# A cross-attention and mixture-of-experts kernel on one core: the first batch's copies in parts, x in four further loads, the gate on ScalarE, and new places in the order

## The chip, the core and the metric

The kernel runs as one program on one core of a Trainium2 chip. Its engines work side by side, each on its own stream in order: TensorE (PE) multiplies matrices, VectorE (DVE), ScalarE (ACT) and GpSimd (Pool) work on rows of 128 partitions, and SyncE (SP) issues copies. ACT and Pool issue copies too. An engine waits on semaphores that others raise. The metric is the device time of one execution in microseconds (us); the median of three runs of the kernel before is 853.96 us (852.0 to 855.2).

## What is computed

32 batches of 100 queries (x, 256 wide) attend to 361 keys of a context in 16 heads of 16; then every row goes through the best two of eight experts.

```python
q = decoded @ Wq.T + bq; k = encoded @ Wk.T + bk; v = encoded @ Wv.T + bv   # 16 heads of 16
attn = jax.nn.softmax(jnp.einsum('bhqd,bhkd->bhqk', q, k), axis=-1)
z = jnp.einsum('bhqk,bhkd->bhqd', attn, v).reshape(B, Sq, D)
return layernorm(z + decoded) * gamma + beta
...
z = _layernorm(x, ln_g, ln_b)
probs = jax.nn.softmax(jnp.einsum('bth,he->bte', z, rW) + rb, axis=-1)
topv, topi = jax.lax.top_k(probs, TOP_K)                 # two of eight, weights w normed to 1
hid = jax.nn.gelu(jnp.einsum('bth,ehf->btef', z, W1) + b1, approximate=False)
outs = jnp.einsum('btef,efh->bteh', hid, W2) + b2
return x + jnp.sum(outs * w[..., None], axis=2)
...
x = x + xattn(ctx_1024, _layernorm(x), ...)
x = x + ffn(_layernorm(x), ...)
```

## The kernel before

**Attention.** Each batch goes through the engines once. `drow` is the normed x of a batch (ACT L1096); PE transposes it (L842), ACT copies that to `dt_s` (L1062), and PE makes q (L850), k in two halves (L832) and v in three thirds (L863). The scores are made in bf16 with nearly float accuracy: q and k are split in three parts each, high, middle and low. ACT makes the high part (`q_part` L1068, `k_part` L1079) and a rest against the full value (L1072, L1083); Pool subtracts (`q_rest` L772, `k_rest` L765); ACT rounds that to the middle part (L1088, L1092); Pool makes the low part (L749, L768). Six pairs of parts are multiplied, and for that six copies put the parts of k into the k stack (L629; its name in the trace is stack_x) and six those of q into the q stack (L623), 16 heads each. PE then makes rows of scores (`s_row` L877), DVE their maxima (`negmax` L1332), and those are split in parts, too (`m_rows`, `m_part` L1207), and copied into the q stack (L613) so that the second product (`s_t` L896) comes out with its maximum taken off. ACT takes the exponential (`p_t` L1155), DVE masks (L1337), PE multiplies by v (`zt` L908). z is written out and read back in another shape (`zscr`, `z_in`, L616, L610); Pool adds it to td (`u` L777), makes the deviation of the norm (`rstd` L780), adds `xb` (L755), and makes the second norm's deviation (`rstd` L758, `nb` L760, `gain` L761), from which ACT makes `zf_s` (L1109), the input of the experts.

**Experts.** PE transposes zf_s (L923) and makes the router's logits (L932). Routing turns them into lists: softmax and choice of two (DVE L295 to L322), counts and places for each expert (L341 to L427), lanes that say which row goes where (L432, L439, L1390), and PE's picks (L947) that gather the lanes. 57 tiles of 128 rows follow, each of one expert. Batches 0 to 19 are routed first and fill 24 tiles; batches 20 to 31 fill the rest. A tile is gathered by Pool (L688, an indirect copy), transposed by PE (L955), scaled by ACT (L1133, L1134), multiplied by W1 (`up`, L967; DVE brings the weight into place as `v_aug`, L1427), put through gelu (ACT L1141), multiplied by W2 (L978). DVE adds the bias (L1438) and multiplies by the gate (L1440), and Pool scatters the result into the output with an add (L703).

**What sets the order.** Code is written once for an iteration of 12 slots (`NG`). Tables give each step a place: in iteration i, step `name` of engine `e` runs at slot `PLACE[e][name] % 12` for batch i + offset, one less for each 12 in the place. `START` holds other places for batch 0, `TAIL` for batches from `TAIL_FROM` on, `ROUTE_PLACE` those of the routing and `TILE_PLACE` those of the early tiles, as 12 i + slot. `due` and `moment` look them up while the code is laid out; there is no choice at run time. Iterations -3 to 2 are written out (`pipeline` with `first=1`, or more for some engines), the middle ones run in a loop.

**x and its norm.** `X_LOADS` are four pieces of x; ACT and SP load the first two (batches 0 to 3, 4 to 11), Pool the others of 10 batches each (L669). DVE sums each batch (`x_sums`), makes variances (`x_variance_step`), Pool takes the root (L665) for the batches of one `X_PARTS` at a time, DVE makes the offset.

**The start.** ACT issues batch 0's six copies into the q stack itself, once the low part is there:

```python
if isinstance(turn, int) and (i, s) == (-3, 4):
    act.wait_ge(pad_written, 3)
    act.wait_ge(q_low_ready, 1)
    for g, p in enumerate(QPART):
        act.dma_start(q_stack[...], q_part[...]).then_inc(q_stacked[0], 16)
```

## Time and profile before

| | |
|---|---|
| median of three runs | 853.96 us (852.0 to 855.2) |
| the profiled execution | 848.4 us, of which 846.7 us are the span of the trace |
| TensorE busy | 752.9 us (89%) |
| VectorE busy | 655.0 us (77%) |
| ScalarE busy | 534.6 us (63%) |
| GpSimd busy | 553.3 us (65%) |
| mean granted clock of TensorE | 0.952 of full speed |
| chain that ended last, by engine | PE 74%, DVE 12%, DMA 4%, issue 4%, POOL 3% |

A busy share says little by itself, since the kernel has stages: a start up to some 40 us, a steady loop over batches up to 505 us, a stretch in which the last batches, the routing and the first tiles overlap up to 690 us, and tiles alone after that. The views of the trace are cut to these stages. A view of waits or a timeline gives in brackets how long an engine had idled before an instruction and whose event ended that.

### The profile page before, as it was taken

What the parts mean: (1) busy time and instruction counts of PE and PEld (TensorE: products, weight loads), DVE (VectorE), ACT (ScalarE), POOL (GpSimd) and SP (SyncE); (2) the same over time, 40 slices, a digit from 0 to 9 for tenths busy, and PEclk for the clock granted to TensorE, in tenths of its full rate; (3) what the DMA queues carried; (4) which work ended last, traced back from release to release, by engine and by line L of the source; (5) the groups of instructions that cost most, each with busy time, mean ns of one, the idle gap of its engine ahead of it and who ended that gap; (6) DMA issues with size and microseconds to landing.
All of it is one profiled execution on the core that took longest, in us unless ns stands there. A gap on an engine that the chain in (4) does not pass through costs nothing.

```text
span 846.7 us, 26238 instructions
## 1 busy us (share of the span) xinstructions
PE 752.9 (89%) x8056; PEld 587.9 (69%) x8057; DVE 655.0 (77%) x1827; ACT 534.6 (63%) x1412; POOL 553.3 (65%) x610
## 2 busy tenths in 40 slices
PE   3489999999999999999999997655797798999994
PEld 2356777777777777777777775444686697999994
DVE  7398998998998998998989997993457865555562
ACT  2246787888888888888878885443363354554551
POOL 5424877777778777777778685333655466676773
PEclk9999999999999999999999999755899899999998
DMA  8765576676676676776776766611243233443441
GB/s 208 140 156 120 123 167 151 158 179 155 157 180 152 155 180 140 178 162 149 174 163 152 188 138 168 205 19 52 43 71 44 46 58 65 68 69 51 66 65 18
DMA packets 152791, 104.43 MB, mean 123 GB/s; under 512 B 68656, under 2 KB 147852, under 8 KB 152608
## 3 DMA queue, kind: packets, MB, share of 16 engines
q1 hardware_dynamic: 132598, 77.03, 40.0%
q0 software_dynamic: 11776, 16.15, 11.5%
q10 hardware_dynamic: 8362, 10.57, 4.3%
q8 instruction: 28, 0.46, 0.2%
q14 instruction: 27, 0.22, 0.1%
HBM read 36.65 MB, written 17.33 MB: 64 GB/s over the span
## 4 chain that ended last, share of the span: by engine, by line
PE 74%; DVE 12%; DMA 4%; issue 4%; POOL 3%; ACT 1%; DVEq 1%; ACTq 1%; POOLq 0%; SPq 0%
PE pj L863 10%; PE s_row L967 10%; PE pj L832 9%; PE s_row L877 9%; PE zt L908 9%; PE s_t L896 9%; PE pj L978 5%; PE zt L978 4%; DVE negmax L1332 3%; PE pj L850 3%; DMA q_stack<-q_part 1%; PE tr L916 1%; PE pj L955 1%; PE tr L932 1%; DVE p_t L1337 1%
## 5 line engine op out<-in xcount | busy, mean ns | idle before, releaser
L1332 DVE TENSOR_REDUCE negmax<-s_row 100x1 f32<-100x361 f32 x512 | 251.3, 523 | 30.3 <-PE s_row L877 23.9
L1155 ACT ACTIVATE p_t<-s_t 128x400 f32<-128x400 f32 x384 | 188.6, 501 | 56.4 <-PE s_t L896 50.1
L877 PE MATMUL s_row<-stack_x,q_stack 125*128 125x361 bf16 x512 | 132.3, 320 | 12.2 <-DVE negmax L1332 5.3
L703 POOL DMA_INDIRECT out_x<-index_space,idx_s x57 | 93.2, 1634 | 72.3 <-DVE index_space L1440 35.9
L896 PE MATMUL s_t<-q_stack,stack_x 128*128 128x100 bf16 x1536 | 128.8, 212 | 9.3 <-ACT p_t L1155 8.6
L896 PEld LDWEIGHTS s_t<-q_stack,stack_x 128*128 128x128 bf16 x1536 | 93.4, 99 | 55.4 <-issue 23.1
L967 PE MATMUL s_row<-w_qkv,v_aug 128*128 128x128 f32 x912 | 118.2, 285 | 12.7 <-DVE v_aug L1427 12.6
L967 PEld LDWEIGHTS s_row<-w_qkv,v_aug 128*128 128x128 f32 x912 | 111.9, 200 | 15.8 <-DVE v_aug L1427 14.4
L1337 DVE TENSOR_SCALAR p_t<-p_t 128x1200 f32<-128x1200 f32 x128 | 102.3, 799 | 6.8 <-ACT p_t L1155 5.6
L863 PE MATMUL pj<-w_qkv,ct 128*128 128x256 f32 x384 | 106.4, 400 | 0.2 <-ACT k_rest L1083 0.2
L1141 ACT ACTIVATE w_qkv<-s_row,b_k 128x128 f32<-128x128 f32 x228 | 65.0, 368 | 63.7 <-PE s_row L967 63.6
L832 PE MATMUL pj<-ct,w_qkv 128*128 128x361 f32 x256 | 94.9, 494 | 10.3 <-DMA bk_s<-in_bk 9.2
L908 PE MATMUL zt<-p_t,v_aug 128*32 128x100 f32 (+1 forms) x3072 | 97.6, 260 | 1.6 <-DVE p_t L1337 1.0
L908 PEld LDWEIGHTS zt<-p_t,v_aug 128*32 128x32 f32 (+1 forms) x3072 | 67.9, 113 | 28.8 <-issue 24.7
L688 POOL DMA_INDIRECT q_part<-zf_d,idx_g x57 | 64.0, 1123 | 22.8 <-issue 15.4
L877 PEld LDWEIGHTS s_row<-stack_x,q_stack 125*128 125x128 bf16 x512 | 47.8, 101 | 43.2 <-DVE negmax L1332 26.8
L863 PEld LDWEIGHTS pj<-w_qkv,ct 128*128 128x128 f32 x384 | 66.9, 193 | 6.2 <-issue 0.3
L777 POOL TENSOR_TENSOR u<-z_in,td 100x256 f32<-100x256 f32 x32 | 47.5, 1483 | 27.2 <-DMA z_in<-zscr 27.2
L832 PEld LDWEIGHTS pj<-ct,w_qkv 128*128 128x128 f32 x256 | 45.5, 196 | 27.2 <-issue 10.4
L780 POOL TENSOR_TENSOR rstd<-var,half 100x1 f32<-100x1 f32 x32 | 33.1, 1035 | 43.5 <-DVE var L1372 43.5
L1427 DVE TENSOR_SCALAR v_aug<-w_s 128x1024 f32 x57 | 40.7, 714 | 26.7 <-issue 22.2
L1133 ACT ACTIVATE w_qkv<-pj,lnb_c,lng_c 128x128 f32<-128x128 f32 x57 | 26.0, 456 | 53.3 <-PE pj L955 53.3
(233 smaller groups left out, 1431.9 us busy)
## 6 DMA issues: line engine op xcount, KB each, us to landing
stack_x<-k_part SPq DMA_DIRECT2D x192, 192.0 KB, 3.8
q_stack<-q_part SPq DMA_DIRECT2D x186, 64.0 KB, 2.0
ct<-in_ctx_t SPq DMA_DIRECT2D x32, 361.0 KB, 4.9
stack_x<-in_w ACTq DMA_DIRECT2D x8, 512.0 KB, 6.4
w_s<-in_w ACTq DMA_DIRECT2D x14, 256.0 KB, 3.1
zscr<-zn SPq DMA_DIRECT2D x32, 100.0 KB
z_in<-zscr SPq DMA_DIRECT2D x32, 100.0 KB
zf_d<-zf_s SPq DMA_DIRECT2D x32, 100.0 KB
```

Source lines behind the costliest of these rows:

```text
L703: pool.indirect_dma_start(out_rows[0:n], bass.IndirectOffsetOnAxis(idx_s[:, k.slot:k.slot + 1], 0), ys[:, k.slot, :], None, bounds_check=n ...
L832: last = nc.tensor.matmul(pj[1][:, 0:KEYS], wk_s[:, c, t * 128:t * 128 + 128], ct[:, a.slot, c, 0:KEYS], start=(c == 0), stop=(c == 1))
L863: last = nc.tensor.matmul(bank[:, kt % 2 * D:kt % 2 * D + D], ct[:, b.slot, c, kt * 128:kt * 128 + 128], wv_s[:, c, :], start=(c == 0), st ...
L877: nc.tensor.matmul(s_row[h % 2][:, 0:KEYS], q_stack[0:MROW, b.slot, h, :], k_stack[0:MROW, b.slot, h, 0:KEYS], start=True, stop=True).then ...
L896: last = nc.tensor.matmul(s_t[g % 2][:, j * Q:j * Q + Q], k_stack[:, b.slot, h, kt * 128:kt * 128 + 128], q_stack[:, b.slot, h, 0:Q], star ...
L908: last = nc.tensor.matmul(zt[32 * j:32 * j + 32, quad * Q:quad * Q + Q], v_aug[0:n, b.slot, kt * H + 4 * quad + j, :], p_t[0:n, quad % 2, ...
L967: last = nc.tensor.matmul(p_h[k.slot][:, j * 128:j * 128 + 128], w1_k[k.slot][:, c * HF + j * 128:c * HF + j * 128 + 128], zgt[:, k.slot, ...
L978: last = nc.tensor.matmul(p_y[k.slot][:, 0:D], hidt[:, k.slot, c * 128:c * 128 + 128], w2_s[:, bass.ds(e, 1), c, :].rearrange("p e f -> p ...
L1141: nc.scalar.activation(hidt[:, k.slot, j * 128:j * 128 + 128], p_h[k.slot][:, j * 128:j * 128 + 128], ACT.Gelu, bias=b1_k[:, k.slot, j:j + ...
L1155: nc.scalar.activation(p_t[:, quad % 2, kt, :], s_t[g % 2][:, 0:4 * Q], ACT.Exp).then_inc(exp_done, 1)
L1332: v.tensor_reduce(negmax[:, b.slot, h:h + 1], s_row[h % 2][0:Q, 0:KEYS], AXIS.X, ALU.max, negate=True).then_inc(max_done, 1)
L1337: v.tensor_scalar(p_t[:, quad % 2], p_t[:, quad % 2], 0.0, None, ALU.max).then_inc(p_ready, 1)
```

## The change

1. Batch 0's copies into both stacks are issued by SP in a new function, `first_stacks`, part by part as each is ready: k high (three copies), q high (three), k middle (two), q middle (two), k low, q low. The issue on ACT and SP's former loop for batch 0's k stack are gone.
2. x comes in six pieces. The first two are as before; batches 12 to 21, 22 to 24, 25 to 28 and 29 to 31 are loaded by ACT at four slots of iterations -2 to 1, no longer by Pool. The sums on DVE are spread over iterations -1 to 3, and the norm's steps go by four parts instead of three.
3. The multiplication by the gate moves from DVE to ACT (`gated`), one tile behind, between the scaling of the tile after next and the gelu of the next.
4. `TAIL` has a table for each of the batches 29, 30 and 31, and `ROUTE_PLACE` and `TILE_PLACE` have other numbers. In the old list tile k has place 393 + 2k.
5. The constants of the routing (`route_c`) are loaded by SP at iteration 27 instead of 2.
6. The places of the steady loop are others, on all five engines, and so are `START`'s.

```diff
-X_LOADS = [slice(0, FIRST), slice(FIRST, 12), slice(12, 22), slice(22, B)]
-TAIL_FROM = B - 2
+X_LOADS = [slice(0, FIRST), slice(FIRST, 12), slice(12, 22), slice(22, 25), slice(25, 29), slice(29, B)]
+X_LOAD_AT = {(-2, 10): 2, (0, 0): 3, (0, 6): 4, (1, 0): 5}
+TAIL_FROM = B - 3
...
+                def first_stacks():
+                    for part, (q_made, k_made, q_count, k_count) in enumerate(((qh_ready, kh_ready, 2, 2), (qm_ready, km_ready, 1, 1), (q_low_ready, k_low_ready, 1, 1))):
+                        sp.wait_ge(k_made, k_count)
+                        for g, p in enumerate(PROD):
+                            if p == part:
+                                sp.dma_start(k_stack[...], k_part[:, 0, p]...).then_inc(k_stacked[0], 16)
+                        sp.wait_ge(q_made, q_count)
+                        for g, p in enumerate(QPART):
+                            if p == part:
+                                sp.dma_start(q_stack[...], q_part[:, 0, p]...).then_inc(q_stacked[0], 16)
...
-                for k in (2, 3):
-                    pool.dma_start(x_all[:, X_LOADS[k], :], x.rearrange("b q d -> q b d")[:, X_LOADS[k], :]).then_inc(x_loaded[k], 16)
...
+                def gated(k):
+                    act.wait_ge(y_biased, k.index + 1)
+                    act.wait_ge(gate_ready, 2 * k.index + 2)
+                    nc.scalar.activation(ys[:, k.slot], ys[:, k.slot], ACT.Copy, scale=gate[:, k.ring:k.ring + 1]).then_inc(y_ready, 1)
+
                 def tile_step(k):
                     if not k.known or k.index + 2 < NT:
                         affine(k.later(2))
+                    if not k.known or k.index >= 1:
+                        gated(k.later(-1))
                     if not k.known or k.index + 1 < NT:
                         gelu(k.later(1))
...
+                        if isinstance(turn, int) and (i, s) in X_LOAD_AT:
+                            k = X_LOAD_AT[i, s]
+                            act.dma_start(x_all[:, X_LOADS[k], :], xv[:, X_LOADS[k], :]).then_inc(x_loaded[k], 16)
...
-                        if isinstance(turn, int) and (i, s) == (-3, 4):
-                            act.wait_ge(pad_written, 3)
-                            act.wait_ge(q_low_ready, 1)
-                            for g, p in enumerate(QPART):
-                                act.dma_start(q_stack[...], q_part[:, 0, p]...).then_inc(q_stacked[0], 16)
...
-                    dve.wait_ge(y_biased, k.index + 1)
-                    v.tensor_scalar(ys[:, k.slot], ys[:, k.slot], gate[:, k.ring:k.ring + 1], None, ALU.mult).then_inc(y_ready, 1)
...
-POOL_PLACE = {"u": 2, "k_low": 13, "rstd": 3, "y": 4, "q_low": 10, "rstd2": 13, ...
+POOL_PLACE = {"u": 1, "k_low": 15, "rstd": 3, "y": 6, "q_low": 12, "rstd2": 12, ...
-TILE_PLACE = [393 + 2 * k for k in range(NF)]
+TILE_PLACE = [393, 393, 395, 396, 397, 400, 404, 407, 407, 409, 411, 413, 416, 416, 418, 419, 420, 421, 423, 427, 431, 431, 432, 434]
```

SP at the start, before: behind the last load of x (in_x) stand the six k copies of batch 0, then the q and k copies of batch 1.

```order
L588 DMA stack_x<-in_x 100x8x256
L629 DMA stack_x<-k_part 16x8x768 x6
L623 DMA q_stack<-q_part 16x8x256 x6
L629 DMA stack_x<-k_part 16x8x768 x6
L593 DMA row_c<-in_gamma 100x256
L593 DMA row_c<-in_beta 100x256
L594 DMA b_s<-in_b 128x32
L606 DMA ct<-in_ctx_t 128x2x361
```

The same place after the change:

```order
L591 DMA stack_x<-in_x 100x8x256
L599 DMA stack_x<-k_part 16x8x768 x3
L604 DMA q_stack<-q_part 16x8x256 x3
L599 DMA stack_x<-k_part 16x8x768 x2
L604 DMA q_stack<-q_part 16x8x256 x2
L599 DMA stack_x<-k_part 16x8x768
L604 DMA q_stack<-q_part 16x8x256
L611 DMA row_c<-in_gamma 100x256
L611 DMA row_c<-in_beta 100x256
L612 DMA b_s<-in_b 128x32
L645 DMA q_stack<-q_part 16x8x256 x6
L653 DMA stack_x<-k_part 16x8x768 x6
```

Twelve copies in six groups, k and q by turns, now stand where six of k stood; the gamma and beta rows come ahead of batch 1's copies.

Pool at the first gathers (q_part from zf_d), before: in front of them the sum y of batch 29, behind them the deviation, the offset and the gain of batch 30's second norm (var, nb, gain).

```order
L752 TENSOR_TENSOR y<-y,row_c 100x256
L755 TENSOR_TENSOR y<-y,xb 100x256
L688 DMA q_part<-zf_d,idx_g 128x258 x4
L758 TENSOR_TENSOR rstd<-var,half 100x2
L760 TENSOR_TENSOR nb<-nmean,rstd 100x2
L761 TENSOR_TENSOR gain<-rstd,unit 100x1
L688 DMA q_part<-zf_d,idx_g 128x258
L777 TENSOR_TENSOR u<-z_in,td 100x256
L688 DMA q_part<-zf_d,idx_g 128x258
```

After the change:

```order
L776 TENSOR_TENSOR y<-y,xb 100x256
L764 TENSOR_TENSOR xb<-stack_x,row_c 100x256
L779 TENSOR_TENSOR rstd<-var,half 100x2
L781 TENSOR_TENSOR nb<-nmean,rstd 100x2
L782 TENSOR_TENSOR gain<-rstd,unit 100x1
L706 DMA q_part<-zf_d,idx_g 128x258 x6
L719 REGISTER_ALU
L721 DMA out_x<-index_space,idx_s 2000x256
L798 TENSOR_TENSOR u<-z_in,td 100x256
```

The deviation, offset and gain of batch 30 stand ahead of the gathers, and six gathers follow each other.

Pool in the steady loop, before: one batch's parts (q_part and k_part are the low parts, m_rows is that of the maxima).

```order
L772 TENSOR_TENSOR q_rest<-q_rest,q_part 128x200
L746 TENSOR_TENSOR m_rest<-negmax,m_rows 100x16
L749 TENSOR_TENSOR q_part<-q_rest,q_part 128x2x100
L740 TENSOR_TENSOR m_rows<-m_rest,m_rows 100x16
L765 TENSOR_TENSOR k_rest<-k_rest,k_part 128x722
L758 TENSOR_TENSOR rstd<-var,half 100x2
L760 TENSOR_TENSOR nb<-nmean,rstd 100x2
L761 TENSOR_TENSOR gain<-rstd,unit 100x1
L768 TENSOR_TENSOR k_part<-k_rest,k_part 128x2x361
L777 TENSOR_TENSOR u<-z_in,td 100x256
```

After the change:

```order
L793 TENSOR_TENSOR q_rest<-q_rest,q_part 128x200
L767 TENSOR_TENSOR m_rest<-negmax,m_rows 100x16
L761 TENSOR_TENSOR m_rows<-m_rest,m_rows 100x16
L685 TENSOR_TENSOR rstd<-ln,half 100x10
L770 TENSOR_TENSOR q_part<-q_rest,q_part 128x2x100
L779 TENSOR_TENSOR rstd<-var,half 100x2
L781 TENSOR_TENSOR nb<-nmean,rstd 100x2
L782 TENSOR_TENSOR gain<-rstd,unit 100x1
L786 TENSOR_TENSOR k_rest<-k_rest,k_part 128x722
L798 TENSOR_TENSOR u<-z_in,td 100x256
L789 TENSOR_TENSOR k_part<-k_rest,k_part 128x2x361
```

The maxima's low part stands ahead of q's, the second norm's deviation ahead of k_rest, and u between k_rest and k's low part instead of behind that. (The rstd of ten columns, from ln, is the root for one part of x and stands in this iteration alone.)

DVE beside the late routing, before: a piece of the lanes (stack_x from stats), then a tile step, with the index idx_s, the bias (two index_space) and the weight v_aug.

```order
L432 TENSOR_TENSOR stack_x<-stats,v_raw 100x528
L439 TENSOR_TENSOR stack_x<-stack_x,stats 100x16x33
L1390 TENSOR_TENSOR stack_x<-stats,v_raw 100x1536
L1433 TENSOR_LOAD te_i
L1433 ISA x2
L1435 TENSOR_SCALAR idx_s<-index_space 128x1
L1438 ISA
L1438 TENSOR_TENSOR index_space<-zt,ct 128x256
L1440 TENSOR_SCALAR index_space<-index_space,gate 128x256
L1425 TENSOR_LOAD te_i
L1425 ISA x2
L1427 ISA
```

After the change, at the lanes:

```order
L435 TENSOR_TENSOR stack_x<-stats,v_raw 100x528
L442 TENSOR_TENSOR stack_x<-stack_x,stats 100x16x33
L435 TENSOR_TENSOR stack_x<-stats,v_raw 100x528
L442 TENSOR_TENSOR stack_x<-stack_x,stats 100x16x33
L1461 TENSOR_LOAD te_i
L1461 ISA x2
L1463 TENSOR_SCALAR idx_s<-index_space 128x1
L1466 ISA
L1466 TENSOR_TENSOR index_space<-pj,ct 128x256
L1453 TENSOR_LOAD te_i
L1453 ISA x2
L1455 ISA
```

The tile step has no second operation on index_space any more, the gate's; the pieces of the lanes stand in other groups between the steps. On PE sixteen up products (L967) stand ahead of the last picks before the change, and twenty after it.

## Rows read from the trace of the kernel before

**Rows 1.** Windows by stage: span, us, busy us by engine, PEclk
```profile
20.00:40.00 20.00, 7.70 (x30) 5.48 (x31) 6.05 (x25) 6.17 (x16) 8.51 (x7) 0.96 0.82 161
...
60.00:505.00 445.00, 441.40 (x5678) 320.73 (x5677) 404.46 (x1018) 360.98 (x929) 332.12 (x412) 1.00 0.69 160
...
580.00:622.00 42.00, 32.59 (x193) 29.66 (x194) 16.42 (x66) 19.84 (x55) 21.13 (x24) 0.78 0.27 52
622.00:672.00 50.00, 37.56 (x248) 33.38 (x246) 38.63 (x133) 21.98 (x61) 25.88 (x20) 0.95 0.32 49
```

**Rows 2.** Waits of PE, 60 to 505 us: total, times, longest
```profile
PE s_row L877 <- DVE negmax L1332: 0.8, 3, 0.3
```

**Rows 3.** PE's timeline, start: start us, us, what, idle before
```profile
28.22 0.60 PE L842 MATMUL pj<-ident,drow 100*128 100x100 f32 x2 [8.96 <-ACT drow L1096]
...
33.85 1.03 PE L863 MATMUL pj<-w_qkv,ct 128*128 128x256 f32 x4
38.96 0.79 PE L877 MATMUL s_row<-stack_x,q_stack 125*128 125x361 bf16 x2 [4.08 <-DMA q_stack<-q_part]
```

**Rows 4.** ACT's timeline at the start
```profile
21.09 0.37 ACT L1088 ACTIVATE q_part<-q_rest 128x200 bf16<-128x200 f32 x1
23.29 4.23 ACTq L1230 DMA_DIRECT2D q_stack<-q_part  x6
```

**Rows 5.** Chain of work that ended last, 15 to 45 us
```profile
26.81 12.10 DMA q_stack<-q_part
```

**Rows 6.** DMA issues, 100 to 500 us: KB each, us to landing
```profile
stack_x<-k_part SPq DMA_DIRECT2D x154, 192.0 KB, 3.8
q_stack<-q_part SPq DMA_DIRECT2D x156, 64.0 KB, 2.0
```

**Rows 7.** Pool's timeline at the start
```profile
10.63 4.92 POOL L669 DMA_DIRECT2D stack_x<-in_x  x2
...
22.64 0.56 POOL L749 TENSOR_TENSOR q_part<-q_rest,q_part 128x200 bf16<-128x200 f32 x1
```

**Rows 8.** Pool's timeline at the first gathers
```profile
575.19 1.20 POOL L688 DMA_INDIRECT q_part<-zf_d,idx_g  x1 [1.27 <-DVE idx_g L1415]
...
580.55 0.73 POOL L758 TENSOR_TENSOR rstd<-var,half 100x2 f32<-100x2 f32 x1
```

**Rows 9.** ACT's timeline there
```profile
581.78 0.60 ACT L1109 ACTIVATE zf_s<-y,nb,rstd 100x256 f32<-100x256 f32 x1 [9.15 <-POOL gain L761]
```

**Rows 10.** Waits of PE from 505 to 690 us
```profile
PE s_row L967 <- DVE v_aug L1427: 12.6, 7, 4.2
...
PE s_t L947 <- DVE stack_x L1390: 4.1, 1, 4.1
```

**Rows 11.** DVE's timeline, one tile step beside late routing
```profile
628.64 0.15 DVE L1435 TENSOR_SCALAR idx_s<-index_space 128x1 uint32<-128x1 f32 x1 [0.67 <-DVE stack_x L319]
...
629.47 0.35 DVE L1440 TENSOR_SCALAR index_space<-index_space,gate 128x256 f32<-128x256 f32 x1
...
631.28 0.14 DVE L1415 TENSOR_SCALAR idx_g<-index_space 128x1 uint32<-128x1 f32 x1
```

**Rows 12.** PE's timeline, up products of two tiles
```profile
687.62 1.95 PE L967 MATMUL s_row<-w_qkv,v_aug 128*128 128x128 f32 x16
...
691.35 1.95 PE L967 MATMUL s_row<-w_qkv,v_aug 128*128 128x128 f32 x16
```

**Rows 13.** SP's timeline in the steady loop
```profile
215.43 3.80 SPq L629 DMA_DIRECT2D stack_x<-k_part  x6
```

**Rows 14.** PE's timeline in the steady loop, next batch's row
```profile
224.54 0.47 PE L877 MATMUL s_row<-stack_x,q_stack 125*128 125x361 bf16 x2
```

**Rows 15.** ACT's timeline in the steady loop
```profile
209.78 0.25 ACT L1207 ACTIVATE m_part<-tr 48x100 bf16<-48x100 f32 x1 [0.68 <-PE tr L887]
```

**Rows 16.** Pool's timeline in the steady loop
```profile
212.10 1.57 POOL L768 TENSOR_TENSOR k_part<-k_rest,k_part 128x722 bf16<-128x722 f32 x1 [0.20 <-ACT k_part L1092]
213.63 1.61 POOL L777 TENSOR_TENSOR u<-z_in,td 100x256 f32<-100x256 f32 x1
```

93 lines of the change are left out of this document (53 added, 40 removed), and 9 rows, old and new, of the table ROUTE_PLACE.

## The prediction, made before the changed kernel ran

> **What bounds the kernel now.** I read the table of busy time by stage first: where TensorE (PE) is full, nothing outside PE can gain. From 60 to 505 us it is busy 441.4 of 445 us, so the steady loop can only lose; from 20 to 40 us it is busy 7.7 of 20, from 580 to 622 us 32.6 of 42, and from 622 to 672 us 37.6 of 50 beside a VectorE (DVE) that is busy 38.6 [rows 1]. Inside the loop PE's waits for DVE's row maxima come to 0.8 us in all [rows 2]. So the change is decided by the start, the tail and what it does to a full loop.
>
> **The start.** PE waits 8.96 us until 28.22 for ScalarE's (ACT) drow, works through batch 1's projections to 33.85 + 1.03 = 34.88, then waits 4.08 us until 38.96 for batch 0's q stack [rows 3]. ACT's last instruction before drow ends at 21.09 + 0.37 = 21.46; then it issues six copies from 23.29, for 4.23 us, which had to wait for the low part of q [rows 4]. The last copy takes 12.10 us to land [rows 5]; in the loop such a copy takes 2.0 us, and one of k 3.8 [rows 6].
>
> The change takes the six issues from ACT. Its drow then runs at about 21.5, and PE's transposes at 22.1: PE starts 28.22 - 22.1 = 6.1 us earlier and ends the projections at 34.88 - 6.1 = 28.8. SP issues the twelve copies part by part, the high parts first, whose inputs are ready before 21 us. At some 0.65 to 0.7 us each (six in 4.23 [rows 4]) the last two go out soon after Pool's low parts, which end at 22.64 + 0.56 = 23.2 [rows 7]: eight copies of high and middle parts are out by then or shortly after, and four more end near 25.6. What then decides is their landing. One end: 2.0 us, hence 27.6, and the first score row comes at PE's 28.8, a gain of 10.2. Other end: 12.10 as before, hence 37.7, a gain of 1.3. I lean to the short end, because the two pieces of x of 1000 KB each that Pool sent from 10.63 [rows 7] are gone from the queues; these batches of x now leave in four pieces from ACT, the first behind batch 1's queries. That piece shares the DMA engines with batch 1's stacks, and DVE's sums wait for it; I take 1 us off for this (0 to 3). Start: -9 (-10 to +2).
>
> A rule weighed here: the Trainium skill's Trainium Kernel Development and Optimization, section Key Constraints, says that copies issued by SP, ACT and Pool run on the same 16 DMA engines, and that issuing from several engines saves only issue time. By it alone the move from ACT to SP would leave the landing of 12.10 us as it is; as a mechanism of this kernel that is the first rival below.
>
> **The tail's first tiles.** Pool runs four gathers from 575.19 on, and only then, at 580.55, the rstd of batch 30's second norm [rows 8]. ACT's zf_s waits 9.15 us for it, until 581.78, and PE's transpose waits for its end, 582.38 [rows 9]. In the new order these rstd rows stand ahead of all gathers. The gathers thus leave the path of zf_s (580.55 - 575.19 = 5.4 us), but they are themselves the path of tile 0, wait for the same index as before, and would stand 1.2 us behind rstd (580.55 to 581.78) where that comes late. The routing on DVE ahead of them is reordered, with no instruction less. I take -2.5, between -4 (most of zf_s's chain) and +1.5 (gathers later by rstd).
>
> **Late routing beside tiles.** Between 505 and 690 us PE waits 12.6 us for v_aug and 4.1 for the last lanes, both DVE's [rows 10]. One tile step on DVE runs from 628.64 to 631.28 + 0.14, 2.78 us, with 0.3 for its start about 3.08; 0.35 of it is the gate's multiplication [rows 11]. PE needs 691.35 - 687.62 = 3.73 us per tile [rows 12]. In the 50 us from 622 to 672 stand nine tile steps and the routing of the late batches: 9 x 3.08 = 27.7, and 50 - 27.7 = 22.3 for routing and its gaps. PE's nine tiles would have needed 9 x 3.73 = 33.6; it was busy 37.6, some of that at a lower clock (0.95 in the mean), and idle 12.4 [rows 1].
>
> After: the multiplication goes to ACT (2.7 a step on DVE), and the picks stand behind twenty up products instead of sixteen, with the routing spread from about tile 6 on. DVE needs 13 x 2.7 + 22.3 = 57.4, PE 13 x 3.73 = 48.5 and some 2 of the routing's matmuls (half of 37.6 - 33.6 = 4; the other half I put to the clock), 50.5. DVE enters with a lead of about one step, 2.7, so some 4 us of waiting stay. That is 12.4 - 4 = 8.4, and 1 of clock. Ahead of it, from 582.4 to 622, PE is idle 42 - 32.6 - 2.4 = 7 us at a mean clock of 0.78 [rows 1], by batch 31's chain between Pool's gathers and scatters; the new order moves batch 31's instructions too, and I take 4 of it. The index of the late tiles now comes close to the tile that first needs it; I leave 1.4 for that. Sum: -12, between -4 (routing still the bound) and -19 (nothing waits).
>
> The gate on ACT costs one instruction of 128 rows by 256, near the 0.60 us of zf_s [rows 9]: 57 x 0.60 = 34 us in all. ACT is busy 22 of 50 us beside the routing [rows 1]; nine more make 27.4. So it is covered by ACT's idle time, and I take 0; uncovered, with all of it ahead of gelu, it would be the 34. Only the last tile lies open: 0.60 for 0.35 and a hop, +0.3. The skill's ScalarE: Activation LUTs, section Rules for kernel authors, tells to keep multiplications on VectorE, not ScalarE. The row agrees in price (0.60 against 0.35); by the rule the edit would cost 57 x 0.25 = 14 us if both engines were bound alike. Here only DVE is, so I don't follow it.
>
> **The steady places.** Nothing can be won (0.8 us of waits), so I bound the loss. Before, the k stack's six copies go out from 215.43 for 3.80 us [rows 13]; the last, 3.2 after the first, lands 3.8 later [rows 6], at 222.4. The next batch's first row starts at 224.54 [rows 14]: 2.1 us of room. In the new order Pool makes q's low part only after the maxima's low part, and ACT makes q's middle part only behind m_part, which ends at 209.78 + 0.25 [rows 15]; then come rstd, k_rest, u and only behind u k's low part (before, u came behind it). About 210.3 for q's middle part, + 0.6 for q's low [rows 7], + 1.2 for rstd and its two [rows 8, 9], + 1.57 for k_rest (as wide as k's low), + 1.61 for u, + 1.57 for k's low [rows 16] is 216.9; with 0.7 of slower pieces 217.6. So the copies go out 1.5 to 2.2 us later and use up the room. I expect 0 to 0.1 a batch over 28 batches: +1. Bounds: 0, and 28 x 1.3 = 36 if landing slips by 1.2 as well. The constants of the routing, loaded at iteration 27 instead of 2, can hold DVE by 0 to 1.5; I take 0.
>
> **Sum** against the profiled execution of 848.4: -9 - 2.5 - 12 + 0.3 + 1 = -22.2, hence 826.2. The median of the runs shown, 853.96, is 5.6 above that execution; so 832, a gain of 22.
>
> **Rivals.**
> 1. Batch 0's copies land as late as before (12.10 us). For it: the DMA engines were busy 0.82 of that stretch [rows 1], and contexts and half of x are still in flight. Against it: the two big loads are gone from there. The start then gives 1.3: 832 + 7.7 = 840.
> 2. DVE stays the bound of the tail: routing is only moved along, or batch 31's chain stalls the tiles elsewhere. For it: 57.4 us of DVE work against 50.5 of PE. Against it: 13 x 0.35 us do leave DVE. The tail gives 4 instead of 14.5: 842.
> 3. The loop loses: k's copies land after PE wants the first row, in every batch; the chain over Pool, SP and the copies starts from the batch before's rows, so a delay comes again each time. It decides from (22 + 4.3) / 28 = 0.94 us a batch. With 1.3 a batch, 832 + 35 = 867. For it: a room of 2.1 and a delay of 1.5 to 2.2. Against it: 0.1 of room is enough to hide all of it.
> 4. The gate's multiplication, in order on ACT ahead of gelu, waits for DVE's add and holds gelu: at 0.2 us a tile, 57 x 0.2 = 11, 843.
>
> **How the numbers follow.** Forecast 0.62, rivals 0.10, 0.10, 0.13 and 0.05. The forecast's own range is 821 to 838: its terms off by start 3, first tiles 2.5, tail 6, loop 5, not all to one side. Rivals 1, 2 and 4 and the half of rival 3 that stays under 0.6 a batch lead up to 849; below the forecast, start, first tiles and tail at their good ends (1 + 1.5 + 7, and 1 for the loop) give 821, and 819 with the spread of the runs. A change under 0.5% (4.3 us) can't be told from none here. Faster, under 849.7: 0.85; within: 0.07, parts of rivals 2 and 3; slower, over 858.2: 0.08, rival 3.
>
> **What would show it.** The first score row near 29 us and drow near 22; PE's wait for v_aug between 505 and 690 us under 6 us and none for the last lanes; tile 20's up product at about 691.35 - 22 = 669; no waits of PE for the k stack between 60 and 495 us. It would be wrong if the first row came past 35, if PE waited for k's copies in most batches, or if DVE were full and PE waiting beside it from 590 to 670 us as before.

## The result, and the profile after

The changed kernel takes 847.25 us in the median of 20 runs (842.1 to 851.8), the kernel before 852.24 in 20 runs in turn with it: the ratio of the two is 0.9943, its 95% interval 0.9925 to 0.9961. It is 5 us faster, where 22 were forecast. The profiled execution of before lies 4 us under its median and that of after 4 us over (850.93, span 848.7), so stages are also compared with the profile of the control, the changed kernel once more, at 843.5 (its median 845.16).

Milestones on PE, taken from the timelines, are the first transposes of z for batches 0, 7 and 27 and the up products of tiles 0, 20 and 56. A column is the stretch from the one to the next, in us.

| kernel | to z of batch 0 | to 7 | to 27 | to tile 0 | to tile 20 | to tile 56 |
|---|---|---|---|---|---|---|
| before | 78.1 | 109.4 | 313.8 | 85.1 | 105.0 | 138.9 |
| after | 77.2 | 115.5 | 311.7 | 86.7 | 99.6 | 141.4 |
| after, control | 73.5 | 113.0 | 312.1 | 86.1 | 99.6 | 140.4 |

The start is the least certain part. Nine profiles of kernels with the start of the changed one have batch 0's transposes between 72.8 and 77.2 us and batch 7's between 185.6 and 192.7; before, in its one profile, has them at 78.1 and 187.5.

The busy table by stage, of after (answers to [rows 1]; columns as there):

```profile
20.00:40.00 20.00, 13.50 (x60) 9.05 (x60) 10.01 (x26) 9.14 (x24) 9.00 (x9) 0.98 0.69 158
60.00:505.00 445.00, 437.92 (x5616) 314.49 (x5617) 400.64 (x1020) 361.76 (x917) 314.59 (x409) 0.99 0.72 158
580.00:622.00 42.00, 31.15 (x226) 27.97 (x218) 17.00 (x71) 19.73 (x53) 25.38 (x28) 0.82 0.27 52
622.00:672.00 50.00, 42.73 (x276) 39.24 (x277) 34.28 (x132) 28.46 (x80) 28.73 (x21) 0.90 0.37 58
```

From 20 to 40 us PE is busy 13.5 us instead of 7.7, from 622 to 672 us 42.7 instead of 37.6; from 580 to 622 us it is busy 31.2 instead of 32.6. But after reaches tile 0 4.7 us later than before. In the window that lies as far ahead of tile 0 as in before, 584.7 to 626.7, it is busy 33.3, so little was won there.

PE's timeline of after: drow's transposes, batch 0's first and seventh score rows, one of batch 3, the transposes of batch 31, a tile behind the late lanes, a tile behind a late gather (answers to [rows 3] and [rows 12]):

```profile
21.99 0.60 PE L863 MATMUL pj<-ident,drow 100*128 100x100 f32 x2 [2.74 <-ACT drow L1117]
...
28.47 0.47 PE L898 MATMUL s_row<-stack_x,q_stack 125*128 125x361 bf16 x2
...
44.38 0.92 PE L898 MATMUL s_row<-stack_x,q_stack 125*128 125x361 bf16 x2 [7.50 <-DVE negmax L1360]
...
122.91 0.77 PE L898 MATMUL s_row<-stack_x,q_stack 125*128 125x361 bf16 x2 [1.51 <-DVE negmax L1360]
...
623.43 0.60 PE L944 MATMUL tr<-ident,zf_s 100*128 100x100 f32 x2 [5.43 <-ACT zf_s L1130]
...
667.59 0.66 PE L976 MATMUL pj<-ident,q_part 128*128 128x128 f32 x2 [4.11 <-ACT w_qkv L1155]
668.05 3.17 PE L988 MATMUL s_row<-w_qkv,v_aug 128*128 128x128 f32 x16
...
705.52 0.69 PE L976 MATMUL pj<-ident,q_part 128*128 128x128 f32 x2 [3.51 <-DMA q_part<-zf_d,idx_g]
706.01 3.62 PE L988 MATMUL s_row<-w_qkv,v_aug 128*128 128x128 f32 x16
709.42 2.95 PE L999 MATMUL pj<-stack_x,w_qkv 128*128 x8
```

The first row stands at 28.47, as forecast (30.12 in the control). New waits are in the brackets: 7.50 at batch 0's seventh row, 5.43 for batch 31's zf_s, 4.11 for ACT's scaling. The 3.51 for a gather are not new; PE's timeline of before has 2.90 there:

```profile
705.40 0.44 PE L955 MATMUL pj<-ident,q_part 128*128 128x128 f32 x2 [2.90 <-DMA q_part<-zf_d,idx_g]
705.68 1.95 PE L967 MATMUL s_row<-w_qkv,v_aug 128*128 128x128 f32 x16
```

What is new is what follows: behind the 4.11 and the 3.51 the up product takes 3.17 and 3.62 us, where before and [rows 12] show 1.95. The granted clock of 706 to 712 us in after, by stage:

```profile
706.00:712.00 6.00, 6.00 (x26) 5.50 (x25) 0.65 (x4) 2.34 (x7) 2.68 (x2) 0.54 0.24 36
```

It is 0.54, near the lower level of 1.2 of 2.4 GHz, after 3.51 us without work. In before it is 1.00 from 705 to 711 us, after 2.90.

DVE's timeline of after, what held the row maxima until 43.8 us, and the variance step before 122.9:

```profile
43.47 0.43 DVE L1300 BATCH_NORM_STATS2 stats<-stack_x 100x6 f32<-100x256 f32 x1 [7.84 <-DMA stack_x<-in_x]
43.81 0.95 DVE L1360 TENSOR_REDUCE negmax<-s_row 100x1 f32<-100x361 f32 x2
...
120.19 2.22 DVE L1310 TENSOR_TENSOR ln<-stats 100x10 f32<-100x10 f32 x1
```

PE's waits of after from 60 to 495 us, the line of the k stack (total, times, longest; forecast: none):

```profile
PE s_row L898 <- DMA stack_x<-k_part: 1.4, 3, 0.6
```

PE's waits of after from 505 to 690 us (answers to [rows 10]):

```profile
PE tr L944 <- ACT zf_s L1130: 17.3, 3, 6.7
...
PE pj L976 <- ACT w_qkv L1155: 5.1, 2, 4.1
...
PE s_t L968 <- ACT stack_x L446: 3.0, 1, 3.0
...
PE s_row L988 <- DVE v_aug L1455: 1.2, 2, 0.7
```

Of the 12.6 us for DVE's v_aug 1.2 are left, and part of the rest stands on ACT now: 4.1 for the scaling of a tile, and 3.0 for the last lanes, where none was expected. The 17.3 us for zf_s are three waits: 6.71 at 576.31 (batch 29), 5.17 at 585.77 (batch 30) and the 5.43 of batch 31; in before it was one, of 8.15 at 582.44. ACT's timeline shows the reasons:

```profile
585.12 0.60 ACT L1130 ACTIVATE zf_s<-y,nb,rstd 100x256 f32<-100x256 f32 x1 [5.25 <-POOL nb L781]
...
650.20 0.51 ACT L1168 ACTIVATE index_space<-index_space,gate 128x256 f32<-128x256 f32 x1 [2.33 <-DVE index_space L1466]
...
666.02 0.74 ACT L446 ACTIVATE stack_x<-stack_x,stats 100x528 bf16<-100x528 bf16 x1 [6.82 <-DVE stack_x L435]
```

ACT stands 6.82 us at a lane piece that needs DVE, with the next tile's scaling (L1154, L1155) queued behind it. The gate's multiplication (L1168, 0.51 us) waits for DVE's add in the same manner: 23.1 us in all, before 16 of the tiles.

GpSimd's timeline of after at batch 3, and at the first gathers (answers to [rows 8]):

```profile
119.37 1.49 POOL L798 TENSOR_TENSOR u<-z_in,td 100x256 f32<-100x256 f32 x1 [0.30 <-DMA z_in<-zscr]
120.83 1.56 POOL L789 TENSOR_TENSOR k_part<-k_rest,k_part 128x722 bf16<-128x722 f32 x1
...
583.45 0.71 POOL L779 TENSOR_TENSOR rstd<-var,half 100x2 f32<-100x2 f32 x1 [0.36 <-DVE var L1404]
...
585.48 1.57 POOL L706 DMA_INDIRECT q_part<-zf_d,idx_g  x1 [0.45 <-issue]
```

Of the signs that the prediction names, the first row, drow (its transposes at 21.99) and the wait for v_aug under 6 us came. The others did not: PE still waits for the last lanes, three times for the k stack, and tile 20's up product stands at 690.7 (684.3 in the control), not at 669.

### The profile page after: what moved, and what is told of

Read it like the earlier page. It is cut to its first block, busy times and chain, and to the rows that moved or that the text cites. A ratio compares the mean times of both kernels' runs of the same rounds, so it can differ in the third digit from the quotient of the medians.

```text
span 848.7 us, 26242 instructions
## 1 busy us (share of the span) xinstructions
PE 755.9 (89%) x8056; PEld 586.7 (69%) x8057; DVE 631.7 (74%) x1779; ACT 563.4 (66%) x1469; POOL 535.6 (63%) x609
## 3 DMA queue, kind: packets, MB, share of 16 engines
q0 software_dynamic: 10944, 14.10, 10.3%
## 4 chain that ended last, share of the span: by engine, by line
PE 62%; DMA 11%; DVE 8%; issue 6%; POOL 6%; SPq 4%; ACT 2%; DVEq 1%; ACTq 0%; POOLq 0%
PE s_row L988 9%; PE pj L884 8%; PE pj L853 8%; PE s_row L898 7%; PE s_t L917 7%; PE zt L929 7%; PE pj L999 4%; PE zt L999 4%; PE pj L871 3%; SPq L653 2%; DMA stack_x<-in_x 2%; DMA out_x<-index_space,idx_s 2%; DMA zscr<-zn 2%; DVE negmax L1360 2%; DMA stack_x<-k_part 2%
## 5 line engine op out<-in xcount | busy, mean ns | idle before, releaser
L988 PEld LDWEIGHTS s_row<-w_qkv,v_aug 128*128 128x128 f32 x912 | 113.0, 202 | 1.8 <-DVE v_aug L1455 1.7
L1365 DVE TENSOR_SCALAR p_t<-p_t 128x1200 f32<-128x1200 f32 x128 | 100.0, 781 | 12.8 <-ACT p_t L1183 12.7
L853 PE MATMUL pj<-ct,w_qkv 128*128 128x361 f32 x256 | 96.1, 500 | 10.3 <-DMA bk_s<-in_bk 9.2
L929 PEld LDWEIGHTS zt<-p_t,v_aug 128*32 128x32 f32 (+1 forms) x3072 | 67.3, 113 | 34.9 <-issue 33.3
L706 POOL DMA_INDIRECT q_part<-zf_d,idx_g x57 | 68.2, 1196 | 17.8 <-issue 15.7
L1154 ACT ACTIVATE w_qkv<-pj,lnb_c,lng_c 128x128 f32<-128x128 f32 x57 | 26.1, 457 | 51.1 <-PE pj L976 44.2
L798 POOL TENSOR_TENSOR u<-z_in,td 100x256 f32<-100x256 f32 x32 | 45.7, 1427 | 18.5 <-DMA z_in<-zscr 17.8
L767 POOL TENSOR_TENSOR m_rest<-negmax,m_rows 100x16 f32<-100x16 f32 x32 | 36.4, 1139 | 32.4 <-ACT m_rows L1248 32.4
```

The lines of the kernel that those rows point to most:

```text
L706: pool.indirect_dma_start(zg[:, k.ring, :], None, zf_rows[0:n], bass.IndirectOffsetOnAxis(idx_g[:, k.ring:k.ring + 1], 0), bounds_check=n ...
L853: last = nc.tensor.matmul(pj[1][:, 0:KEYS], wk_s[:, c, t * 128:t * 128 + 128], ct[:, a.slot, c, 0:KEYS], start=(c == 0), stop=(c == 1))
L929: last = nc.tensor.matmul(zt[32 * j:32 * j + 32, quad * Q:quad * Q + Q], v_aug[0:n, b.slot, kt * H + 4 * quad + j, :], p_t[0:n, quad % 2, ...
L988: last = nc.tensor.matmul(p_h[k.slot][:, j * 128:j * 128 + 128], w1_k[k.slot][:, c * HF + j * 128:c * HF + j * 128 + 128], zgt[:, k.slot, ...
L1365: v.tensor_scalar(p_t[:, quad % 2], p_t[:, quad % 2], 0.0, None, ALU.max).then_inc(p_ready, 1)
```

## The experiments

All are edits of the changed kernel and hold one more register operation on GpSimd, which bounds a wait's value at the scatters; the control holds it, too. Ratios are to the kernel before on the same chip, with 95% intervals; single stages come from one profile each, and between profiles of one kernel they differ by up to 3.7 us up to batch 0, and by up to 2.5 later. The control, the runs with x by GpSimd, late sums and old tables were on one chip, the others in groups on further ones; runs of different groups are compared by their ratios.

**Control.** No further edit.

> The changed kernel once more, as a control beside the others, with nothing but a register operation on Pool at each late scatter that bounds the value of a wait. Both theories: within 0.3% of the changed kernel, 0.994 of before, first score row at 28.5 us, PE's wait for row maxima near 7.5 us at 37 to 44 us.

845.16 us, 0.9919 (0.989 to 0.9947): no difference from the changed kernel that is clear of the intervals. But the wait of 7.5 us for the row maxima, expected here again, is missing, and batch 1's first row stands at 43.16 instead of 49.91. Of the nine profiles with this start one other has such a wait, the run on batch 31's chain (DVE waits 4.09 us for x, PE 3.75 for the maxima).

**x by GpSimd at the start, as before the change.**

```diff
-X_LOAD_AT = {(-2, 10): 2, (0, 0): 3, (0, 6): 4, (1, 0): 5}
+X_LOAD_AT = {}
+                for k in range(2, len(X_LOADS)):
+                    pool.dma_start(x_all[:, X_LOADS[k], :], ...).then_inc(x_loaded[k], 16)
```

> The four later loads of x are all sent by Pool at the start again, as 2 MB were before; everything else as changed. Theory A (the old landing of 12 us came from the 2 MB in the queues): batch 0's stacks land late, first score row at 33 to 38 us, but no wait of DVE for x later; time between 3 us less and 3 us more than the changed kernel. Theory B (the stacks are early because they are issued in parts, whatever else is in the queues): first row still under 30.5 us and the wait of 7.5 us gone: 6 us less, ratio 0.987.

850.76 us, 0.9971 (0.995 to 0.9992), 5.6 us over the control on the same chip, more than either theory had. PE's timeline, batch 0's first row:

```profile
39.32 0.79 PE L901 MATMUL s_row<-stack_x,q_stack 125*128 125x361 bf16 x2 [10.83 <-DMA q_stack<-q_part]
```

Sent by SP and in parts, the copies still come at 39.3 with x in the queues, and at 30.1 in the control without it. So x makes them late, and the way of issuing does not cure that. That x made the 12.10 us of [rows 5] too, where ACT issued, fits this; x moved alone, with ACT still issuing, was not run.

**Sums of batches 12 to 21 all in iteration 0.**

```diff
-X_SUM_AT = {(-1, 6 + n): 12 + n for n in range(6)}
-X_SUM_AT.update({(0, 1 + n): 18 + n for n in range(4)})
+X_SUM_AT = {(0, 1 + n): 12 + n for n in range(10)}
```

> The ten sums over batches 12 to 21 move from iterations -1 and 0 to iteration 0 alone. Theory A (the start's gain was taken back because DVE stands in front of the load of batches 12 to 21 while score rows wait behind it): the wait of 7.5 us goes, the first transposes of z come 6 to 9 us earlier (near 70 us), time 7 us less than the changed kernel, ratio to before 0.985. Theory B (the first 60 us are bound by the bytes to be moved, the wait only shows where it is noticed): another wait of PE of 5 us or more stands in its place, for batch 1's stacks or maxima, ratio 0.993 to 0.996.

848.26 us, 0.995 (0.9921 to 0.9979). PE's timeline, batch 1's first row:

```profile
46.21 0.76 PE L898 MATMUL s_row<-stack_x,q_stack 125*128 125x361 bf16 x2 [5.93 <-issue]
```

Here DVE can't wait for x ahead of the maxima, and batch 1's rows still come later than the control's 43.16. As the second theory had it, other waits stand in the place of the 7.50: these 5.93, and 2.76 at batch 2's first row.

**That piece of x sent behind batch 1's copies** (its sums and norm steps follow later).

```diff
-X_LOAD_AT = {(-2, 10): 2, (0, 0): 3, ...
+X_LOAD_AT = {(-1, 9): 2, (0, 0): 3, ...
```

> The load of batches 12 to 21 leaves 11 slots later, behind batch 1's k copies, and its sums stand in iterations 0 and 1, its variance in iteration 2. Theory A (that megabyte delays batch 1's copies and holds DVE, whichever comes first): no wait of PE over 2 us between 30 and 50 us, first z transposes at 68 to 72 us, time 2 to 6 us less than the control. Theory B (the copies of batch 1 are late for other reasons, such as the chain over its low parts): first z still at 73 us or later.

850.78 us, 1.001 (0.9989 to 1.0031): worse. Batch 1's rows stand at 45.26, behind 5.33 us of waiting. The piece did not get behind the copies: ACT sends it at 36.35, and SP sends batch 1's six k copies from 33.45 to 37.26. So the run doesn't tell whether that piece delays them; from batch 0 to batch 7 it needs 116.2 us, with the later sums, instead of the control's 113.0.

**Four pieces of five batches** (their sums and variance steps follow later, too).

```diff
-... slice(12, 22), slice(22, 25), slice(25, 29), slice(29, B)]
+... slice(12, 17), slice(17, 22), slice(22, 27), slice(27, 32)]
-X_LOAD_AT = {(-2, 10): 2, (0, 0): 3, (0, 6): 4, (1, 0): 5}
+X_LOAD_AT = {(-2, 10): 2, (0, 0): 3, (1, 0): 4, (2, 0): 5}
```

> The changed kernel with the four later x loads as four pieces of five batches (12 to 16 where the first was, the others at the starts of iterations 0, 1 and 2), their sums and variance steps moved behind them. Theory, that the early score rows are lost to bytes (x and the k copies share the queues): with half a megabyte less ahead of batch 1's copies its rows start at 42 to 43 us (44 to 46 now), the first z transposes at 70 to 71 us (73.5 in the control) and the whole gains 2 to 4 us. Rival, that batch 1's copies are late by their own issue and not by x: rows at 44 to 46 us as now, no change in the time; and what was gained early may be lost again by batch 3 or 4 where VectorE takes the later sums.

847.57 us, 0.9963 (0.9944 to 0.9981): no gain. Batch 1's rows come at 41.95, as the bytes would have it, but then 2.84 us go at 48.49, 2.25 at 65.99 and 2.49 at 85.16, each 5.8 to 6.0 us behind a piece of x (42.66, 60.19 and 79.12), all on a copy of score maxima.

**All of it later**, to see the start with no x: the same four pieces at iteration 1 (two), 2 and 3, the sums in iterations 2 to 4.

> The changed kernel with every later x load put off to iterations 1 to 3 (four pieces of five batches at iteration 1 slot 0 and slot 6, iteration 2 and iteration 3), the sums in iterations 2 to 4. It is meant to show the start with no x in the queues. Theory of the bytes: batch 1's rows start at 41 to 42 us, batch 2's near 57, first z transposes at 70 us or before; behind it VectorE's crowded sums in iterations 2 to 4 cost some of it, so the whole is -3 to +2 us against the control. Rival, that the start is held by something else than bytes: first z transposes at 73 us or later as in the control, and the whole slower by what the sums cost.

852.66 us, 1.0 (0.9978 to 1.0021), slower than expected: from batch 0 to batch 7 it needs 123.1 us. But it shows the mechanism. ACT's, then SP's, then PE's timeline:

```profile
59.02 0.33 ACTq L1207 DMA_DIRECT2D stack_x<-in_x  x1
```
```profile
59.29 0.79 SPq L633 DMA_DIRECT2D q_stack<-m_part  x1
```
```profile
43.59 0.47 PE L897 MATMUL s_row<-stack_x,q_stack 125*128 125x361 bf16 x2 [0.26 <-issue]
...
58.35 0.47 PE L897 MATMUL s_row<-stack_x,q_stack 125*128 125x361 bf16 x2
...
65.84 0.52 PE L916 MATMUL s_t<-q_stack,stack_x 128*128 128x100 bf16 x4 [3.27 <-DMA q_stack<-m_part]
```

Batch 1's rows start at 43.59 and batch 2's at 58.35, in before at 52.05 and 67.88: while no x is on the way, a lead of 8.5 to 9.5 us is kept. In the control, with x, batch 1's rows are as early (43.16), batch 2's come at 60.80. Then a piece of 500 KB goes out at 59.02, a copy of 9.4 KB goes out 0.27 us behind it, and PE loses 3.27. The chain of work that ended last has that copy's landing (start, us):

```profile
59.29 6.51 DMA q_stack<-m_part
```

Behind the pieces of 81.97 and 100.75 PE loses 0.82 and 2.14 on the same copy of the next batches. The 3.02 us at 81.30, 10.6 behind the piece of 70.72, have no releaser in the profile. That is 9.2 us in all, as much as the start had won; the sums beside a full loop may have cost the rest.

**Ten pieces of two batches**, tried last, on the best version below; its control is that version again. The sums have other places, those of the run with pieces of five.

```diff
+... slice(12, 14), slice(14, 16), slice(16, 18), ... slice(30, 32)]
+X_LOAD_AT = {(-2, 10): 2, (-1, 1): 3, (-1, 4): 4, (-1, 8): 5, (0, 2): 6, (0, 6): 7, (0, 10): 8, (1, 2): 9, (1, 6): 10, (1, 10): 11}
```

> The best version so far (gathers, chain, variance and lanes) with x's later 20 batches in ten pieces of two (205 KB each) over iterations -2 to 1 and not in four of 307 to 1024 KB, the sums a little later. Theory of block size, that a big piece holds the small copies behind it (one score-maxima copy took 6.5 us to land with a piece of 512 KB sent 0.3 us ahead): the waits of 2 to 3 us at the start shrink below 1 us each, batch 7's transposes come 2 to 4 us earlier than in the best version, and so does the end. Theory of bytes, that the engines of the queues are full in this stretch: the waits are spread, batch 7 within 1 us of the best version's, the time the same within 1.5 us.

> The best version so far once more, unchanged, as the control for the run beside it, on another chip than its first time. Both theories: 834 to 838 us, ratio to before 0.978 to 0.984.

833.01 us, 0.9782 (0.976 to 0.9803), against 834.97, 0.9797 (0.9771 to 0.9824). PE's timelines, all waits over 0.6 us from 40 to 80 us, small pieces first:

```profile
43.52 0.47 PE L897 MATMUL s_row<-stack_x,q_stack 125*128 125x361 bf16 x2 [1.74 <-issue]
...
47.42 0.35 PE L916 MATMUL s_t<-q_stack,stack_x 128*128 128x100 bf16 x4 [0.67 <-DMA q_stack<-m_part]
...
75.28 0.47 PE L897 MATMUL s_row<-stack_x,q_stack 125*128 125x361 bf16 x2 [1.03 <-issue]
```
```profile
44.70 0.47 PE L899 MATMUL s_row<-stack_x,q_stack 125*128 125x361 bf16 x2 [2.27 <-issue]
...
49.31 0.35 PE L918 MATMUL s_t<-q_stack,stack_x 128*128 128x100 bf16 x4 [1.36 <-DMA q_stack<-m_part]
...
63.09 0.47 PE L899 MATMUL s_row<-stack_x,q_stack 125*128 125x361 bf16 x2 [2.76 <-issue]
...
72.66 0.77 PE L899 MATMUL s_row<-stack_x,q_stack 125*128 125x361 bf16 x2 [1.19 <-DVE negmax L1361]
```

3.4 us of waits instead of 7.6, and batch 7's transposes at 183.3 instead of 187.8 (186.3 in the other profile of the best version); with pieces of five and the same sums they stood at 187.7. In the chains of work that ended last one copy can be compared, that of batch 1's maxima, which SP sends 0.26 to 0.41 us behind a piece of x: behind 500 KB (pieces of five), 300 KB (the control) and 200 KB (start, us):

```profile
43.07 5.37 DMA q_stack<-m_part
```
```profile
44.09 3.42 DMA q_stack<-m_part
```
```profile
44.45 2.92 DMA q_stack<-m_part
```

PE waits 2.84, 1.15 and 0.67 us for it. In all thirteen profiles with 300 KB at this place the copy lands after 3.23 to 4.23 us, and behind 500 KB it never landed in less than 5.37. So the size of the piece ahead sets how late the copy lands. Whether the whole time follows is less sure: the medians differ by 2 us only, with intervals that overlap.

**The last x part's variance in slots 8 to 11, two steps each.**

```diff
-if isinstance(turn, int) and i in (1, 4) and 4 <= s < 12:
+if isinstance(turn, int) and i == 4 and 8 <= s < 12:
+    x_variance_step(3, 2 * s - 16)
+    x_variance_step(3, 2 * s - 15)
```

> The eight steps of the variance of x's last part move from slots 4 to 11 of iteration 4 to slots 8 to 11, two in each. Theory A (the first of them stands 2.2 us on DVE beside Pool's u and k low, and holds the row maxima that PE waits for): the step of batch 3's z behind batch 2's falls from 17.7 to about 15.8 us, PE's wait of 1.5 us near 119 us goes, time 2 us less than the control. Theory B (batch 3 loses its time to something else, as all variants of the changed kernel do): the step stays at 17.5 or more.

845.36 us, 0.993 (0.9903 to 0.9958). The step takes 0.82 us where it doesn't stand beside GpSimd's u and k low, instead of 2.22; batch 3 takes 15.6 instead of 17.7 us; half of that is gone again by batch 7, and the time shows nothing.

**The tables of before for tail, routing and tiles**, the rest as changed; and that with the gate's multiplication back on DVE, which leaves the start and the steady places alone.

```diff
-TAIL = {29: ..., 30: ..., 31: ...}
+TAIL = {30: OLD_TAIL, 31: OLD_TAIL}     # ROUTE_PLACE and TILE_PLACE as before, too
```

> The tables of the tail, the routing and the early tiles are those of before; gate on ScalarE and all else as changed. Theory A (the new tables gained about 5 us between the last batch's z and tile 20 and lost some of it around the late tiles' index): 2 to 6 us slower than the changed kernel, ratio about 0.999. Theory B (the tables are worth nothing, the gate's move alone gave the gain there): within 1.5 us of the changed kernel, 0.994.

845.97 us, 0.9932 (0.99 to 0.9965): the tables are worth 0.8 us, far within the intervals.

> Only the start (batch 0's copies by part, x in four later loads) and the steady places of the change; the late tables and the gate's multiplication as before the change. By the forecast's terms this alone would be 8 us below before (9 off for the start, 1 on for the places). Theory now, that the early gain is given back to the bytes of x and k by batch 3 while the steady loop keeps about 2 us: 1 to 3 us below before, ratio 0.9965 to 0.999, first tile to tile 20 about 105 us. Rival, that the start's gain is kept and the tail lost it: 6 us or more below before.

849.26 us, 0.9967 (0.9944 to 0.999): start and places together gave 3 us, the gate about as much again. From tile 0 to tile 20 it needs 104.5 us, as before; with the gate on ACT 100.8.

**The gate's multiplication on DVE again, new tables.**

```diff
-                        gated(k.later(-1))
+                    v.tensor_scalar(ys[:, k.slot], ys[:, k.slot], gate[...], None, ALU.mult).then_inc(y_ready, 1)
```

> The changed kernel with the gate's multiplication back on VectorE, right behind the bias addition of the same tile, everything else as changed. Theory, that moving the multiplication was most of what the tail gained: first tile to tile 20 takes about 104 us again (99.6 in the control), VectorE is busy 2.4 us more per tile beside the queries, and the whole comes out 3 to 5 us slower than the control. Rival, that the reordered tables alone brought it: first tile to tile 20 stays within 1.5 us of the control's 99.6 and the time does not move.

848.72 us, 0.9968 (0.9946 to 0.999), against 0.9919 of the control on another chip; the intervals meet. But tile 0 to tile 20 takes 96.4 us, less than the control's 99.6, against the theory; 5.2 go after tile 20, with 1.7 and 1.3 us of waiting for v_aug and 4.4 for the gather. So in this one profile the new tables lean on a gate on ACT, at another place than I had said.

**Batch 31's chain earlier in GpSimd's order.**

```diff
-31: ... 'ACT': {'td': 8, 'u': 3, ...  'POOL': {'u': -1, 'rstd': 1, 'xb': -6, 'y': 4, ...
+31: ... 'ACT': {'td': 8, 'u': 1, ...  'POOL': {'u': -1, 'rstd': 0, 'xb': -6, 'y': 1, ...
```

> On Pool batch 31's first deviation stands one tile earlier and its y ahead of tile 4's gather and scatter; its normalisation on ScalarE two slots earlier. Theory A (batch 31's chain stalls tile 7 because it queues behind gathers and scatters): PE's wait of 5.4 us for zf_s goes, the step from tile 6's up product to tile 7's falls from 11.5 to 4 to 6 us, time 3 to 7 us less than the control. Theory B (DVE bounds this stretch anyway, the wait moves on to the late routing): tile 7 earlier, but tile 20's up product within 1.5 us of the control's, time the same.

842.32 us, 0.9895 (0.9859 to 0.993), an interval that overlaps the control's. PE's timeline there:

```profile
617.88 0.39 PE L945 MATMUL tr<-ident,zf_s 100*128 100x100 f32 x2 [3.56 <-ACT zf_s L1131]
```

The wait is 3.56 us instead of 5.43, not gone as expected, and the transposes behind it take 0.39 instead of 0.60; tile 0 to tile 20 takes 97.1.

**ACT's lane pieces behind the tile steps of their slot.**

```diff
+                        for k in tiles_at(turn, i, s):
+                            tile_step(k)
                         for m in range(4):
                             if at(f"query1{m}"):
                                 queries(act, 1, ...)
```

> ScalarE's four pieces of the late lanes stand behind the tile steps of their slots instead of ahead of them. Theory A (a lane piece that waits for DVE holds the scaling of the next tile behind it): ScalarE's wait of 6.8 us near 660 us and PE's wait of 4.1 us for the scaled tile go, with the half clock after it: 3 to 5 us less than the control. Theory B (PE would wait for DVE at the picks instead): the wait before the picks grows by what is saved, time within 1 us of the control.

844.61 us, 0.9937 (0.9911 to 0.9962): no change. PE's waits from 600 to 690 us:

```profile
PE s_t L969 <- ACT stack_x L446: 4.3, 1, 4.3
PE s_row L989 <- DVE v_aug L1456: 4.2, 4, 1.2
```

The wait for ACT's scaling (4.0 in the control) goes; that for the last lane piece grows from 2.7 to 4.3 and that for v_aug from 1.2 to 4.2: behind ACT it was DVE.

**Gathers of tiles 24 and 25 ahead of tile 20's scatter, their index at the start of DVE's step.**

```diff
+                    if k.known and k.index == NF - 3:
+                        for n in range(3):
+                            to_gather(Tile(0, NF + n))
                     if not k.known or k.index >= 1:
                         result(k.later(-1))
```

> The changed kernel with the row numbers of tiles 24 to 26 worked out at the start of VectorE's step for tile 21 (all four stood at its end) and Pool's gathers of tiles 24 and 25 ahead of the scatter of tile 20 (behind it now). Theory, that tile 23's wait of 3.5 us for the gather, with the half clock behind it (up 3.6 and down 2.9 us in place of half of that each), is real loss at the end: wait and half clock go, tile 20 to the end takes 152 to 154 us (157 in the control), the whole gains 4 to 6 us. Rival, that the wait only moves to the next tile, or to the gates of tile 21 behind VectorE's extra work: the stretch stays at 156 to 158 us.

840.75 us, 0.9871 (0.9844 to 0.9898). PE's timeline, tile 23:

```profile
696.73 0.44 PE L977 MATMUL pj<-ident,q_part 128*128 128x128 f32 x2
697.00 1.95 PE L989 MATMUL s_row<-w_qkv,v_aug 128*128 128x128 f32 x16
698.79 1.89 PE L1000 MATMUL pj<-stack_x,w_qkv 128*128 x8
```

Neither the wait nor the slow products are there; tile 20 to tile 56 takes 136.0 instead of 140.4, and 2.9 less than in before, which has the wait, too.

**Joined.**

> The changed kernel with two of the earlier edits together: GpSimd's gathers of tiles 24 and 25 ahead of the scatter (alone 840.75 us, ratio to before 0.9871) and batch 31's chain earlier in GpSimd's order (alone 842.32, 0.9895; the control stood at 0.9919). Theory of separate waits: the two gains of 4.1 and 2.0 us add up, 838 to 839.5 us, ratio near 0.985, first tile to tile 20 near 97 us and tile 20 to the last tile's up near 136. Rival, one bound behind them: no better than the better of the two, 840 to 841.5.

838.22 us, 0.9836 (0.9803 to 0.987).

> As the run before it, and the last x part's variance steps in later slots (two to a slot), which alone took 1 us or less off (845.36). Theory of separate waits: 0 to 1 us below the run before it, third to fourth batch's transposes about 16 us apart and not 18. Rival, that batch 3's loss is taken back by a later batch: the same within 0.7 us.

837.44 us, 0.9813 (0.9782 to 0.9845).

> As the run before it, and ScalarE's lane pieces behind the tile steps of their slot, which alone gained nothing (844.61 against 845.16) since PE then waited for VectorE's row copies instead. Theory of separate waits: with batch 31's chain earlier VectorE has the room, and 1 to 2 us go. Rival, that VectorE bounds the tiles beside the queries: no change within 0.7 us, the waits for v_aug above 3 us.

836.09 us, 0.9808 (0.9778 to 0.9838). The first two add up; each of the others brings a median 1 us lower, within its interval. With the small pieces of x the best version stands at 833.01, 19 us below before in the same group, and some 12 below the control of another group.

## Why the prediction was wrong

**Start: forecast -9, of which the table keeps 4.6 at batch 0 and 1.0 at batch 7; by the medians start and places together are worth 3.** The landing was right: the first row stands at 28.47, 30.12 in the control. The failed step is "That piece shares the DMA engines with batch 1's stacks ... I take 1 us off for this (0 to 3)". It prices one piece of x beside one batch's copies and puts the other three pieces, and the batches behind, at nothing. Batch 1's stacks did cost about that, 1.17 us of waiting in the control. The lead was lost behind them:

| first score row of batch | 0 | 1 | 2 | 3 | 6 |
|---|---|---|---|---|---|
| before | 38.96 | 52.05 | 67.88 | 83.79 | 130.64 |
| after, control | 30.12 | 43.16 | 60.80 | 79.17 | 128.35 |
| best version with small pieces | 29.93 | 43.52 | 58.45 | 75.28 | 124.64 |

From batch 0's first row to batch 7's transposes PE waits 10.3 us in the control and 3.4 in before. In the control 4.6 of it are for DVE's row maxima (3.2 in before); the longest of these, 1.52 at 118.75, stands behind a variance step of 2.22. Another 1.2 are for a copy of maxima and 1.1 for k copies. The last 3.4 stand ahead of the first rows of batches 1 and 2, where the profile names no releaser; that they are x's doing is inferred from the run with all of x later, which has 0.26 and nothing there. These 6.9 us more than in before are most of the 8.0 that are missing.

In before, x crossed while PE waited for the q stack anyway: 0.98 of the DMA engines' time from 26 to 34 us, then 0.40. Windows of before:

```profile
26.00:34.00 8.00, 5.78 (x23) 4.26 (x24) 5.16 (x21) 3.00 (x8) 0.36 (x1) 1.00 0.98 191
34.00:46.00 12.00, 7.06 (x28) 4.46 (x27) 4.81 (x10) 2.90 (x6) 7.07 (x5) 0.86 0.40 106
```

and of after:

```profile
26.00:34.00 8.00, 7.19 (x36) 4.77 (x36) 4.97 (x11) 3.92 (x11) 5.68 (x5) 1.00 0.53 140
34.00:46.00 12.00, 3.63 (x17) 1.63 (x15) 3.51 (x9) 2.06 (x6) 0.66 (x2) 0.71 0.94 184
```

The bytes are still to be moved; they now stand between PE and batch 1's and 2's copies, at 0.94 here, and in the control at 0.77 from 34 to 46 us and 0.76 from 46 to 60 (before: 0.57). My landing times of 3.8 and 2.0 us [rows 6] were of a loop without x. The price of a piece of 500 KB was 0.8 to 3.3 us of waiting for one copy of maxima, that of 300 KB 0.96 to 1.96, that of 200 KB 0.67. DVE's wait of 7.84 us for x is in the profile of after, one of 4.09 in that of batch 31's chain, and none in the control's; why the same load lands so differently stays open. The Trainium skill's Trainium Kernel Development and Optimization, section Key Constraints, says that copies issued by SP, ACT and Pool run on the same 16 DMA engines. The prediction worked it out as a rival for batch 0's copies only; the traces agree with it for the later ones: SP's copy of maxima landed after 5.37 us behind 500 KB from ACT and after 2.92 behind 200 KB.

**First tiles: forecast -2.5, measured +1 to +1.6.** The first gather starts at 585.48, 10.3 us later than in [rows 8]. The loop's end accounts for 3.1 of that (batch 27's transposes at 504.4 and 501.3). Two steps failed. One is "wait for the same index as before": DVE makes the index at 579.69 instead of 573.99, 2.6 us later beyond the loop's 3.1, because PE's picks, from which it comes, start at 576.70 behind the wait of 6.71 for batch 29's zf_s (568.82 in before, behind 4.42). The other is "would stand 1.2 us behind rstd", which priced the gathers' new place by rstd alone: from index to gather it takes 5.8 us instead of 1.2, since GpSimd's xb, the wait for DVE's var (rstd starts at 583.45), rstd, nb and gain stand between. ACT's wait for batch 30 did fall from 9.15 [rows 9] to 5.25, but with batch 29's PE waits 11.9 us for zf_s ahead of tile 0, where it waited 8.15. This is read from the traces, not tried by a run of its own; with the old tables the stretch takes 86.4 us, so the new ones brought nothing there.

**Late routing: forecast -12, measured -5.4 up to tile 20.** The wait for v_aug fell from 12.6 to 1.2, as forecast (under 6), but "some 4 us of waiting stay" was wrong: I counted DVE against PE and left out ACT, which now stands between them in order. Its lane pieces and the gate wait for DVE, and the tiles' scaling stands behind. In the control 7.9 us stay there: 4.0 for the scaling, 2.7 for the last lanes, 1.2 for v_aug. With the lane pieces out of the way DVE itself was the bound again: rival 2 held in part. Of the 4 us for batch 31's chain next to nothing came: before waits 4.24 for v_aug at 611.49, the control 5.53 for batch 31's zf_s at 617.54. The edit of that chain alone gave 2.5 from tile 0 to tile 20, in one profile. Of the 5.4 us the gate's move gave 3.7, by the two runs with the old tables (104.5 and 100.8).

**The late index: I left 1.4, and tile 20 to tile 56 takes 1.5 more than before.** The size is right by luck. The wait for the gather, 3.5, was not brought by the change: before has 2.90 there, and the run with old tables and gate on DVE 3.49. I had not seen it in the trace of before. What differs most is the two products behind it, 6.6 us in after and 5.0 in the control instead of 3.8; the run with the old tables and the gate on DVE has them slow, too (3.02 and 2.51), so the new tables are not needed for it. Taking the gathers ahead of the scatter removes a loss that before has as well.

**Gate: -3 in the medians.** With the old tables and with the new ones the multiplication on ACT is worth some 3 to 4 us (0.9932 against 0.9967, 0.9919 against 0.9968), each pair with intervals that meet or overlap. The edit of the gate thus gained, and rival 4 did not decide, although its wait exists (2.33 at 650.20, 23.1 us in all). The price is near the forecast's 0.60: 0.51 us for 0.35.

**Steady places: forecast +1, measured -1.7** over 20 batches, and 1.4 us of waits for the k stack; rival 3 was wrong. "Nothing can be won" failed, too; what won the 1.7 us stays open. Rival 1, that the copies land late, is what the run with x on GpSimd shows: issuing by SP was not enough, x had to go. Whether that alone would have done was not run.

By the columns of before and the control, 16.6 us of the forecast's 22.2 are missing: 8.0 up to batch 7, 3.5 at the first tiles, 7.8 from there to the end (-3.9 for -11.7), less 2.7 in the steady loop.

## What to carry to other kernels

When a change frees a start from its loads, ask what else waited at that time for free: the bytes have to cross later, beside copies that are then on the path, so price every piece of them beside each batch that it meets, by the share of the DMA engines in that stretch, and send them in small pieces. Look for a wait in the trace of before, too, before you call it a price of the change. Where work moves from a bound engine to an idle one, count what the idle one stands still for in order, not only its busy time. And where several waits are left, remove the ones with a slow product behind them first; they added up here.

## What the runs showed of the hardware

A copy of 9.4 KB took 5.37 to 6.51 us to land when a load of 500 KB had been issued 0.26 to 0.41 us ahead of it from another engine, 3.23 to 4.23 behind 300 KB and 2.92 behind 200 KB. A difference on DVE of 100 rows by 10 took 2.22 us while GpSimd ran two operations back to back, 0.82 in a later slot, and 0.16 for the part of x before (72.85). Behind PE's waits of 3.5 to 4.1 us one up product took 3.0 to 3.6 us in place of 1.95, at a granted clock of 0.54 behind one of them; behind the 2.90 us of before it took 1.95, at 1.00.
